# Local attention with half key tiles of two heads side by side, and a last expert stage in parts of 10 and 6 sequences

**Profiler page.** How to read it: one execution, slowest core, us unless ns; L and a number is a source line. 1 busy time by engine, 2 the same in 40 slices (tenths; PEclk the granted TensorE clock), 3 DMA queues, 4 the chain that set the end, 5 groups by cost and what they waited for, 6 DMA issues and landing times. The chain is left out here.

```text
span 6440.4 us, 119418 instructions
## 1 busy us (share of the span) xinstructions
PE 5169.5 (80%) x38243; PEld 2651.9 (41%) x38243; DVE 3534.8 (55%) x5646; ACT 3143.4 (49%) x7099; POOL 2546.3 (40%) x2162
## 2 busy tenths in 40 slices
PE   5999789688876999988999998765316999976894
PEld 2444334243333665643565663333201222232684
DVE  5777422476745665643566654446326988921233
ACT  1666633265663555542565653324002877852452
POOL 3333100322205877741788861104573222116135
PEclk7999989799997999998999999887556999977997
DMA  3434111233320000011000000002102333211132
GB/s 95 106 106 109 43 44 52 60 97 96 96 50 19 7 7 7 7 52 44 8 6 6 5 3 4 2 0 63 32 10 58 93 86 93 77 47 42 48 84 86
DMA packets 317739, 313.44 MB, mean 49 GB/s; under 512 B 85382, under 2 KB 242722, under 8 KB 315298
## 3 DMA queue, kind: packets, MB, share of 16 engines
q1 hardware_dynamic: 300834, 285.80, 16.4%
q0 software_dynamic: 16384, 20.69, 1.2%
HBM read 172.15 MB, written 136.32 MB: 48 GB/s over the span
## 5 line engine op out<-in xcount | busy, mean ns | idle before, releaser
L714 ACT ACTIVATE a_prob<-a_PB 128x512 f32<-128x512 f32 x2304 | 1252.2, 596 | 521.0 <-PE a_PB L590 389.9
L638 PE MATMUL a_PO<-a_prob,a_V 128*32 128x256 f32 (+3 forms) x8192 | 724.8, 427 | 20.1 <-ACT a_cn L687 19.9
L822 DVE TENSOR_REDUCE a_blocks<-a_PA 128x8 f32<-128x1024 f32 x512 | 608.6, 1215 | 134.8 <-PE a_PA L590 134.3
L825 DVE TENSOR_REDUCE a_neg<-a_PA 128x2 f32<-128x1024 f32 x512 | 592.1, 1215 | 55.6 <-PE a_PA L603 55.6
L603 PE MATMUL a_PA<-a_KS,a_QS 48*128 48x512 bf16 (+3 forms) x3072 | 476.0, 349 | 160.5 <-DVE a_blocks L822 46.3
L2395 DVE TENSOR_REDUCE f1a_neg<-f1a_PA 128x2 f32<-128x384 f32 (+1 forms) x512 | 267.2, 522 | 474.0 <-PE f1a_PA L2197 461.6
L2325 POOL TENSOR_TENSOR f1a_prob<-f1a_prob,f1a_inv 128x384 f32<-128x384 f32 (+1 forms) x512 | 394.4, 773 | 314.0 <-DVE f1a_inv L2399 314.0
L620 PE MATMUL a_PB<-a_QS,a_KS 51*128 51x512 bf16 (+3 forms) x3072 | 452.4, 332 | 67.9 <-ACT a_prob L714 42.6
L2289 ACT ACTIVATE f1a_pt<-f1a_PT 128x512 f32<-128x512 f32 (+1 forms) x512 | 278.4, 544 | 358.6 <-PE f1a_PT L2206 355.3
L2282 ACT ACTIVATE f1a_prob<-f1a_PA,f1a_neg 128x192 f32<-128x192 f32 (+1 forms) x1024 | 405.5, 404 | 96.0 <-DVE f1a_neg L2395 95.8
L603 PEld LDWEIGHTS a_PA<-a_KS,a_QS 48*128 48x128 bf16 x3072 | 119.9, 95 | 700.7 <-issue 333.3
(11 more groups left out here) (441 smaller groups left out, 10410.8 us busy)
## 6 DMA issues: line engine op xcount, KB each, us to landing
a_spill<-a_qkp SPq DMA_DIRECT2D x576, 128.0 KB, 2.4
a_QS<-a_spill SPq DMA_DIRECT2D x384, 96.0 KB, 2.6
a_KS<-a_spill SPq DMA_DIRECT2D x384, 96.0 KB, 2.7
a_raw<-a_cn SPq DMA_DIRECT2D x192, 72.0 KB
f_rows<-tokens_in SPq DMA_DIRECT2D x78, 128.0 KB
tokens_out<-f_rows SPq DMA_DIRECT2D x78, 128.0 KB
tokens_in<-f1g_zero SPq DMA_DIRECT2D x9, 1024.0 KB, 13.8
a_heads<-a_raw SPq DMA_DIRECT2D x32, 256.0 KB, 3.2
```

What stands on the lines that cost most here:

```text
L638: mm = nc.tensor.matmul(PO[32 * j:32 * j + 32, first:last], V[:, par, t, 8 * e + pr], prob[:, k % st.ring, e, c + first - q0:c + last - q0 ...
L714: nc.scalar.activation(prob[:, k % st.ring, e], PB[:, ring_b.slot(0, ("b", s, e))], ACT.Exp, scale=scale).then_inc(pb_used, 1)
L822: nc.vector.tensor_reduce(to, of, AX, ALU.max).then_inc(pa_used, 1)
L825: nc.vector.tensor_reduce(neg[:, t, pr], PA[:, bank:bank + 2], AX, ALU.max, negate=True).then_inc(pa_used, 1)
```

**Old kernel.**

| what | us |
| --- | --- |
| time, median of 3 runs (6454.31 to 6466.12) | 6456.31 |
| the profiled execution's own time | 6442.17 |
| its span in the profile | 6440.4 |
| TensorE busy from 2020 to 2820 us (local attention, layer 0) | 762.37 |
| TensorE busy from 3100 to 3860 us (local attention, layer 1) | 730.81 |
| TensorE busy from 6030 to 6200 us (expert tiles, no gathers until 6189) | 167.40 |
| TensorE busy from 6347 to 6440 us (after the last tile) | 10.60 |
| GpSimd busy from 6347 to 6440 us | 65.28 |

**Reference program.**

```python
q = l2norm(q) * qs
k = l2norm(k) * ksc
q, k = rotary_xpos(q, k)
# blocks of 64 queries see their own block of keys and the one before it
sim = jnp.einsum('bhwid,bhwjd->bhwij', bq, bk)
mask = (i < j) | (i > j + WINDOW) | (j == -1)
sim = jnp.where(mask, -jnp.finfo(sim.dtype).max, sim)
attn = jax.nn.softmax(sim, axis=-1)
out = jnp.einsum('bhwij,bhwjd->bhwid', attn, bv)
```

```python
shared = new_gelu(xf @ Wfc_s + bfc_s) @ Wproj_s + bproj_s
topk_p, topk_i = jax.lax.top_k(probs, TOP_K)
for e in range(N_EXPERTS):
    h = new_gelu(xf @ Wfc[e] + bfc[e]) @ Wproj[e] + bproj[e]
    routed = routed + h * gate[:, e:e + 1]
return (shared + routed)
```

**Modification.** In the local attention a full unit's scores of both heads lie side by side without a gap, 384 columns. The first head keeps its own 128 keys first and the 64 earlier ones behind them, the second head the earlier ones first. So columns 128 to 256 hold the earlier keys of both heads, and three transposes of 128 columns do. The value products of the earlier keys take 64 rows each: the second head's from the upper half of the partitions, where those values are, the first head's from a copy of the values in the lower half, which a DMA makes. The score product of the first head is issued in two pieces.
The expert stage takes 10 sequences in its first part and 6 in its second, 47 and 31 tiles. The weighing and mixing of the first part's 20 pairs is spread over tiles 53 on, one each 1.35 tiles; two of its pairs and the 12 of the second part come after the last tile.

```diff
-HT = 39
+FB = 10
 def token_experts_phase(net):
-    HB, HN, NX = B // 2, TT // 2, 2 * HT
+    tokens = [FB * NT, (B - FB) * NT]
+    starts = [0, FB * NT, TT]
+    tiles_of = [2 * P * n // TS + E8 - 1 for n in tokens]
+    NX = sum(tiles_of)
...
-        C0 = HT + 5
-        CP = HN // 2
+        first_pairs = tokens[0] // 2
+        mix_at = {tiles_of[0] + 6 + j * 27 // 20: j for j in range(first_pairs)}
+        late = [j for i, j in mix_at.items() if i >= NX - 1] + list(range(first_pairs, TT // 2))
...
             def rank():
...
-                for lag in range(1, HN):
-                    nc.tensor.matmul(PK[:, :, lag:], ones[:], both[:, :, 0:HN - lag], start=False, stop=(lag == HN - 1))
+                for h in range(2):
+                    for lag in range(1, tokens[h]):
+                        nc.tensor.matmul(PK[:, starts[h] + lag:starts[h + 1]], ones[:], both[:, starts[h]:starts[h + 1] - lag],
+                                         start=False, stop=(h == 1 and lag == tokens[h] - 1))
...
             def gather(j):
-                written = HT * TS * (1 if j < CP else 2)
+                written = (tiles_of[0] if j < first_pairs else NX) * TS
...
 def local_attention_phase(net, name, l):
+        vlow = sb("vlow", [DH64, 2, NT - 1, PAIRS, DH64])
-        prob = sb("prob", [P, 4, 2, 2 * P])
-        pt = sb("pt", [P, 2, 2, 2, P])
+        prob = sb("prob", [P, 4, 2, SPAN])
+        pt = sb("pt", [P, 2, 3, P])
...
+            def move(b, par, t):
+
+                v_out.wait(sp, b, t + 1)
+                pv_done.wait(sp, b - 2, PAIRS * (t + 2))
+                sp.dma_start(vlow[:, par, t], v[DH64:P, par, t].rearrange("p (h e n) -> p h e n", e=2, n=DH64)[:, :, 0]).then_inc(v_moved[t].sem, 16)
...
             def scores(b, par, u):
...
                 for e in range(2):
                     rows = slice(e * DH64, (e + 1) * DH64)
-                    nc.tensor.matmul(PA[:, u % 2, e, c0:2 * P], qT[rows, par, hp, t * P:(t + 1) * P], kT[rows, par, hp, k0:(t + 1) * P],
-                                     start=False, stop=True).then_inc(scored.sem, 1)
+                    runs = [(c0, (t + 1) * P - SPAN + c0, SPAN - c0)] if e or not t else [(0, t * P, P), (P, t * P - WINDOW, WINDOW)]
+                    for to, k0, n in runs:
+                        mm = nc.tensor.matmul(PA[:, u % 2, e, to:to + n], qT[rows, par, hp, t * P:(t + 1) * P], kT[rows, par, hp, k0:k0 + n],
+                                              start=False, stop=(to + n == SPAN))
+                    mm.then_inc(scored.sem, 1)
 
             def turn_probs(b, u):
...
+                flat = prob[:, u % 4].rearrange("p e n -> p (e n)")
+                if t:
+                    nc.tensor.transpose(PT[:, 0], flat[:, P:2 * P], ident)
                 for e in range(2):
-                    for kt in range(0 if t else 1, 2):
-                        tr = nc.tensor.transpose(PT[:, 2 * e + kt], prob[:, u % 4, e, kt * P:(kt + 1) * P], ident)
+                    tr = nc.tensor.transpose(PT[:, 1 + e], flat[:, 2 * P * e:2 * P * e + P] if t else prob[:, u % 4, e, WINDOW:], ident)
                 tr.then_inc(p_turned.sem, 1)
 
             def context(b, par, u):
...
-                for kt in range(0 if t else 1, 2):
-                    for e in range(2):
-                        h = 2 * hp + e
-                        mm = nc.tensor.matmul(PO[e * DH64:(e + 1) * DH64, hp], v[:, par, t - 1 + kt, h * DH64:(h + 1) * DH64],
-                                              pt[:, u % 2, e, kt], start=(kt == 0 or t == 0), stop=(kt == 1),
-                                              tile_position=(0, e * DH64))
+                for e in range(2):
+                    h = 2 * hp + e
+                    mm = nc.tensor.matmul(PO[e * DH64:(e + 1) * DH64, hp], v[:, par, t, h * DH64:(h + 1) * DH64], pt[:, u % 2, 1 + e],
+                                          start=True, stop=(t == 0), tile_position=(0, e * DH64))
+                for e in range(2 if t else 0):
+                    half = slice(e * DH64, (e + 1) * DH64)
+                    of = v[half, par, t - 1, (2 * hp + 1) * DH64:(2 * hp + 2) * DH64] if e else vlow[:, par, t - 1, hp]
+                    mm = nc.tensor.matmul(PO[half, hp], of, pt[half, u % 2, 0], start=False, stop=True, tile_position=(e * DH64, e * DH64))
                 mm.then_inc(pv_done.sem, 1)
...
             def probs_out(b, u):
...
-                nc.scalar.activation(pt[:, u % 2, :, k0:], PT[:].rearrange("p (e k) n -> p e k n", e=2)[:, :, k0:],
-                                     ACT.Copy).then_inc(p_here.sem, 1)
+                nc.scalar.activation(pt[:, u % 2, k0:], PT[:, k0:], ACT.Copy).then_inc(p_here.sem, 1)
```

More of the change, by code:

```diff
@@ L1578 @@
 TS = 256
-HT = 39
+FB = 10
 def token_experts_phase(net):
     nc, d, X, H = net.nc, net.d, net.X, net.H
-    HB, HN, NX = B // 2, TT // 2, 2 * HT
+    tokens = [FB * NT, (B - FB) * NT]
+    starts = [0, FB * NT, TT]
+    tiles_of = [2 * P * n // TS + E8 - 1 for n in tokens]
+    NX = sum(tiles_of)
+    STEPS = tokens[0] * P // TS
     gate = net.MOD[:, 3, 5]
@@ L1602, in token_experts_phase @@
         first = sb("first", [P, 2, E8])
-        step = sb("step", [P, 16])
+        step = sb("step", [P, STEPS])
         p = sb("p", [P, TT, E8])
@@ L1606, in token_experts_phase @@
         hot = sb("hot", [P, 2, TT, E8])
-        both = sb("both", [P, 2, HN, E8], BF16)
+        both = sb("both", [P, TT, E8], BF16)
         half = sb("half", [P, 2, E8], BF16)
@@ L1654, in token_experts_phase @@
         block = ctx.enter_context(nc.Block())
-        C0 = HT + 5
-        CP = HN // 2
+        first_pairs = tokens[0] // 2
+        mix_at = {tiles_of[0] + 6 + j * 27 // 20: j for j in range(first_pairs)}
+        late = [j for i, j in mix_at.items() if i >= NX - 1] + list(range(first_pairs, TT // 2))
         def mixes_at(i):
-            j = (i - C0) // 2
-            return j if (i - C0) % 2 == 0 and 0 <= j < CP else None
+            return mix_at.get(i) if i < NX - 1 else None
         def tile_of(n):
@@ L1681, in load @@
             def load(t):
-                sp.wait_ge(scattered[t // HT], 16 * 2 * HN)
+                h = int(t >= tiles_of[0])
+                sp.wait_ge(scattered[h], 16 * 2 * tokens[h])
                 if t >= 2:
@@ L1736, in rank @@
                 pe.wait_ge(consts, 2)
-                pe.wait_ge(counted, 2)
-                PK = PT[:, 0].rearrange("p (h n e) -> p h n e", h=2, e=E8)
+                pe.wait_ge(counted, 3)
+                PK = PT[:, 0].rearrange("p (n e) -> p n e", e=E8)
                 nc.tensor.matmul(PK, tri[:], both[:], start=True, stop=False)
-                for lag in range(1, HN):
-                    nc.tensor.matmul(PK[:, :, lag:], ones[:], both[:, :, 0:HN - lag], start=False, stop=(lag == HN - 1))
+                for h in range(2):
+                    for lag in range(1, tokens[h]):
+                        nc.tensor.matmul(PK[:, starts[h] + lag:starts[h + 1]], ones[:], both[:, starts[h]:starts[h + 1] - lag],
+                                         start=False, stop=(h == 1 and lag == tokens[h] - 1))
                 nc.tensor.matmul(PT[:, 1, 0:2 * E8], ones[:], half[:].rearrange("p h e -> p (h e)"), start=True, stop=True).then_inc(ranked, 1)
@@ L1808, in _ @@
             down(NX - 1)
-            for j in range(CP, 2 * CP):
+            for j in late:
                 turn_back(j)
@@ L1870, in scatter @@
             def scatter(h):
-                for n in range(HN * h, HN * (h + 1)):
+                for n in range(starts[h], starts[h + 1]):
                     for c in range(2):
@@ L1893, in _ @@
             for h in range(2):
-                pool.wait_ge(scattered[h], 16 * 2 * HN)
+                pool.wait_ge(scattered[h], 16 * 2 * tokens[h])
                 for r in range(2):
-                    pool.wait_ge(stored[r], 16 * ((HT * (h + 1) + 1 - r) // 2))
-                for j in range(CP * h, CP * (h + 1)):
+                    pool.wait_ge(stored[r], 16 * ((sum(tiles_of[:h + 1]) + 1 - r) // 2))
+                for j in range(starts[h] // 2, starts[h + 1] // 2):
                     gather(j)
@@ L1916, in _ @@
             nc.vector.tensor_scalar(below[:], iota, -float(E8), None, ALU.add)
-            nc.vector.tensor_scalar(step[:], kf[:, 1, 0:16], float(TS), None, ALU.mult)
+            nc.vector.tensor_scalar(step[:], kf[:, 1, 0:STEPS], float(TS), None, ALU.mult)
             nc.vector.memset(first[:, 0], 0.0)
-            nc.vector.memset(first[:, 1], float(HT))
+            nc.vector.memset(first[:, 1], float(tiles_of[0]))
             link(nc.vector.tensor_tensor(upto[:], iota.unsqueeze(1).broadcast_to([P, E8, E8]), iota.unsqueeze(2).broadcast_to([P, E8, E8]), ALU.is_le))
@@ L1937, in _ @@
                     link(nc.vector.scalar_tensor_tensor(p[:], hot[:, 0], -2.0, p[:], ALU.mult, ALU.add))
-            nc.vector.tensor_tensor(both[:].rearrange("p h n e -> p (h n) e"), hot[:, 0], hot[:, 1], ALU.add).then_inc(counted, 1)
```

(79 more changed lines are left out.)

**Forecast.** Attention was taken as set by TensorE, busy over 95%, the kernel's end by gathers GpSimd issues 1.30 us apart. Sum: 6456 - 19 (attention) - 17 (expert stage) = 6420 us, range 6390 to 6440.

**Outcome.** Change in run time: +0.31%.

The kernel became slower: 6473.18 us (median of 18 runs, 6447.43 to 6488.54) against 6450.27 us (19 runs, 6437.02 to 6466.67), ratio 1.0031 with a 95% interval from 1.0020 to 1.0041. The forecast was 6420 us, faster, with 6440 as the upper end. The profiled execution took 6482.81 us, its span is 6481.0 us.

What follows compares the result with a forecast made beforehand.

Steps and rivals of the forecast that it cites:

- the attention: Two local attention layers, set by TensorE: 0.12 us less per unit, half of it lost to waiting, about 19 us less.
- the expert stage: Same 78 tiles, 16 fewer gathers at the end (21 us), less 2 us stalls and 2 us counting products: about 17 us less.
- half-row value products: Attention unit: the number of value products stays, two get half the rows, 0 to 0.1 us less.
- the transpose: Attention unit: one transpose of four goes away, 0.15 us less of TensorE's stream.
- the split score product: Attention unit: one score product is cut in two, estimated at 0.05 us more.
- half of a saving would turn into waiting for VectorE's rotation: Attention: time saved in two units before the value projection becomes waiting for VectorE's untouched chain, so half won't arrive.
- The end of the expert stage: After the last tile: 48 gathers instead of 64, issued by GpSimd 1.30 us apart, 21 us less.
- The denser mixing: Expert tiles: first part's pairs mixed every 1.35 tiles, just slower than 5.2 us of gathers per pair; 2 us for stalls.
- strongest rival: Split scores and half-height switching lose 15 us in attention, denser mixing stalls tiles over 21 us: near 6475 us; slower 0.04.

**Why the prediction was wrong.**

The kernel was forecast at 6420 us, 30 us faster than the measured time before, and came out 22.9 us slower. Two terms failed: the attention, put at 19 us less, cost time, since the form of its new products had no price in the sum; and the expert stage, put at 17 us less, gave nothing, since what denser gathers do to the tiles beside them was put at 2 us.

**The main cause: in the attention, half-row value products in their own tile form cost 0.15 us a unit instead of saving up to 0.1.** The prediction took a unit's stream of 1.97 us, subtracted 0.15 us for the transpose and 0 to 0.1 us for half the rows, added 0.05 us for the split score product, and so came to 0.12 us less. Measured are 0.12 us less for the transpose, 0.06 us more for the split and 0.15 us more for the value products: 2.06 us, 0.09 more. The reason is the change of form. Four value products of 128 rows and 64 columns take 0.59 us in one group (8 recorded matmuls) before, and two, as in a sequence's first block, 0.37 us (4 recorded matmuls); so a group has some 0.15 us of its own and 0.22 us for each two products. Two in one form and two in the other are two groups: 0.37 + 0.37 = 0.74 us. With the second pair put back on all 128 rows, the other head's keys mixed in, the four took 0.59 us, the unit 1.91, and the kernel 6426.09 us, against 6470.33 us with the half rows and 6445.56 us for the kernel before: 44 us hang on the form of these products. With the attention's change alone the kernel took 6470.33 us, ratio 1.0034 (1.0020 to 1.0048), which is the whole of the measured loss.

Half the rows gave nothing, because the two products of 64 rows and 64 columns run beside each other just as those of 128 rows and 64 columns did: they start 0.01 us apart in either form, and two products take 0.37 us with 64 rows as with 128. The Trainium skill, "TensorE: Matmul & The Clock Gate", Part 3, says that products on different tiles of the array run at the same time, with starts about 4 ns apart; the trace's 0.01 us, its last digit, is of that size. It follows that the split by columns already had the gain that the split by rows could bring.

**The split score product was sized rightly for a unit** (0.06 us measured, 0.05 taken), and mattered more for the kernel: with the first head's score product in one piece the kernel took 6448.99 us, within the noise of before, 21 us less than with two pieces.

**That half of a saving would turn into waiting for VectorE's rotation held in direction, and worked for the loss too.** Between the q and k projections and the v projection of a block 0.13 us of slack stood before; with two units of 2.06 us this stretch grew only from 4.07 to 4.13 us (3443.91 to 3447.98 before, 3416.29 to 3420.42 after), not by 0.18. TensorE's waits for the rotation fell from 6.8 to 5.3 us in 200 us without standstills (3260 to 3460 before, 2240 to 2440 after). Two sequences grew by 0.9 us, where 24 full units times 0.09 us would be 2.2.

**The end of the expert stage came as forecast, the tiles before it did not.** 16 gathers less after the last tile, 1.30 us each, were put at 21 us; 21.8 us were measured. The denser mixing of the first part was charged 2 us; the tiles took 27.5 us more (303.6 to 331.1). The prediction asked only if GpSimd's rate, 5.2 us for a pair's gathers, could keep up with the mixing, and not what gathers without pauses do to the engines under which they run. With the parts of 10 and 6 alone the kernel took 6459.23 us against 6454.74, ratio 1.0003 (0.9991 to 1.0015): nothing won. With half of those gathers left out and the same mixing it took 6418.24 us, the tiles 293.6 us, and TensorE's idle time under them fell from 25.9 to 2.6 us. So what took the gain away is the gathers under the tiles, and the traces say which: those issued back to back. Before, GpSimd waited mostly some 3 us for a free buffer after every four, because a pair was mixed only every second tile, and TensorE never stopped there (busy for 92.00 of 92 us), though the gathers were nearly as dense as after (46 in those 92 us, 65 in 125 us). In the run with the parts of 10 and 6 alone the gathers come in six bursts of 12 to 16 with pauses of at most 1.8 us inside, and in each TensorE's first stop comes 8 to 12 us after the burst's start, that is after 6 to 9 gathers; in the one burst of 16 before it comes after 10.6 us. A group of four is over by then.

The stops cost twice, by the idle time and by the granted clock, which fell behind them to the lower of its two levels, 1.2 GHz (0.50 from 6266 to 6279 us, after a stop of 2.39 us up to 6265.34). Under the first part's gathers TensorE was idle for 8.9 us before (157.00 - 148.11) and 24.6 us after (155.00 - 130.43), and the mean clock was 0.97 and 0.89, which leaves out some 5 and 17 us of full clock. By this estimate the two make 28 us of difference, and the tiles took 27.5 us more.

What TensorE lacks in these moments is not shown. It stops inside a group of 16 products that waits for nothing. ScalarE too stops once inside a group of four activations, for 1.98 us, with its products done; VectorE waits for TensorE. Instructions that arrive late would be an obvious suspect: the profile lists two instruction queues among the DMA queues, one with 321 packets of 16 KB, the other with 195 of 8 KB. The Trainium skill, "Advanced Engine Details and Errata", ISA Cache, says that instructions are kept in lines of 16 KB, 256 instructions each; the size agrees with the packets of the first queue. But the traces speak against it here: no packet of either queue is in flight in the three longest series of stops (6243.4 to 6257.5, 6320.0 to 6330.6 and 6364.0 to 6370.8 us with the parts of 10 and 6 alone), and a fourth, up to 6287.2 us, goes on for over 4 us after the only packet near it. No run tested it. The cause stays open.

The two terms together, from the two profiles: +14 us of steady units and some 3 us of standstills in the attention, +27.5 us in the tiles, -21.8 us at the end, 23 us in all against 22.9 us between the medians. That these agree so well is in part luck: the two profiled executions are 40.6 us apart.

**The prediction had described this outcome and given it a chance of 0.04.** Its strongest rival was a kernel near 6475 us (6473.18 measured), with 15 us lost in the attention (17.5 measured) to the split score product and the switching between half-height products, and tiles stalled by more than the 21 us of the end (27.5 measured). What was missing was a price for either: the fixed part of a group could be read from the units of two and of four value products in the trace before, and the stalls from its first 16 gathers.

**What to carry to other kernels.**

Price a run of small products as a fixed part for the group plus a part for each product, from two groups of different length in the trace, before splitting it into two forms: here the change of form (0.15 us) cost more than the transpose that it saved (0.12 us), and halving rows saved nothing where column tiles already ran side by side. Before making indirect transfers denser under running tiles, look for a place in the old trace where they come without pauses: the tiles there (16 gathers, TensorE busy for 25.00 of 33 us at a granted clock of 0.84) hinted at the price that the tiles under denser gathers would pay. Where two changes act on different stages, run each alone; here the attention lost by its own cost, and the expert stage lost its gain by what it did to the tiles beside it.

**What the runs showed of the hardware that was not expected.**

- In this stream a group of products in a new tile form costs about 0.15 us beyond its products: 0.37 us for 4 recorded matmuls of 128 rows and 64 columns, 0.59 us for 8. The transposes behave alike, 0.37 us for two, 0.47 for three, 0.59 for four.
- Under bursts of 12 to 16 indirect transfers TensorE stops inside groups without waits, 0.2 to 1.5 us at a time and for the first time 8 to 12 us after the burst begins; the granted clock of such a stretch is lower (0.90 over 152 us, against 1.00 over 117 us with half of the transfers), so the tiles lose twice. Under transfers in fours with pauses of mostly 3 us it doesn't stop (92.00 of 92 us busy).
- In one of the attention's two layers TensorE stands still for 2 to 3 us at the start of every second sequence, and two sequences take 2 to 5.5 us more there; this happens in five pairs of that layer and one or none of the other. Which layer it is changes with the kernel: layer 0 in the kernel before (790.6 against 780.8 us), layer 1 with the attention's change (781.4 against 806.5 us), layer 0 again with the score product in one piece (798.2 against 775.0 us). A comparison of one layer alone would mislead by 10 to 25 us. The instruction queue with the 16 KB packets goes with it: in the layer without standstills it carried nothing from 2240 to 2700 us after, in the other 43 packets from 3240 to 3740 us; in the kernel before it is 40 packets in the first window and 10 in the second, which holds that layer's one standstill, and with the score product in one piece 39 and 2. So in the attention the standstills come with instruction loads; no run tested that they are the cause.
